# Second attention pass of a four-layer graph network: three pairs of PSUM banks for the sums, one bank for the scores with the turned one-hots, one for all small products

**Profiler page.** The page is one execution under the profiler, slowest core; times in us unless marked ns, Lnnn a source line. Parts: engine busy times, 40 slices in busy tenths (PEclk is TensorE's granted clock), DMA queues, the critical chain, the costliest instruction groups (busy, mean ns, idle before and its releaser), DMA issues. The chain is left out here.

```text
span 3375.3 us, 60092 instructions
## 1 busy us (share of the span) xinstructions
PE 2851.1 (84%) x15715; PEld 1807.1 (54%) x15715; DVE 2490.5 (74%) x6119; ACT 1937.3 (57%) x6284; POOL 2169.2 (64%) x2289
## 2 busy tenths in 40 slices
PE   5799889999989798688888695999999896889875
PEld 4666555555556454355555453677777653333332
DVE  8799789999977554699999743888888774444444
ACT  0478745555542354499999621888888753333333
POOL 1777667777767532677777365777777215777774
PEclk9999989999999899799999897999999996655665
DMA  5334478888870588888777555777777354333334
GB/s 176 104 100 127 121 249 263 263 263 263 264 186 31 182 322 353 266 258 250 243 234 235 146 172 185 228 230 231 232 232 232 82 234 145 104 103 102 103 104 104
DMA packets 260601, 651.41 MB, mean 193 GB/s; under 512 B 66781, under 2 KB 115626, under 8 KB 253498
## 3 DMA queue, kind: packets, MB, share of 16 engines
q0 software_dynamic: 141840, 474.50, 45.7%
q1 hardware_dynamic: 118442, 173.08, 15.7%
HBM read 505.42 MB, written 145.27 MB: 193 GB/s over the span
## 5 line engine op out<-in xcount | busy, mean ns | idle before, releaser
L2127 POOL DMA_INDIRECT a_rows<-table,met x568 | 549.9, 968 | 213.2 <-issue 137.5
L3705 PE MATMUL ps<-rows_in,hot_w 128*128 128x256 f32 x832 | 441.5, 641 | 103.7 <-ACT hot_w L3667 63.0
L1330 POOL DMA_INDIRECT rows_in<-table,met x416 | 412.1, 991 | 143.0 <-issue 101.7
L3655 POOL DMA_INDIRECT rows_in<-table,met x416 | 404.2, 972 | 144.1 <-issue 119.2
L3730 DVE TENSOR_TENSOR xs<-xs,ps 128x256 f32 x416 | 175.2, 421 | 302.3 <-PE ps L3705 299.6
L3705 PEld LDWEIGHTS ps<-rows_in,hot_w 128*128 128x128 f32 x832 | 194.0, 287 | 351.3 <-ACT hot_w L3667 196.8
L3667 ACT ACTIVATE hot_w<-hot,met 128x128 f32<-128x128 f32 x416 | 166.6, 401 | 372.0 <-PE ps L3705 347.8
L2605 PE MATMUL ps<-a_rows,a_hot 128*128 128x260 f32 x1136 | 318.1, 404 | 17.3 <-DVE acc L2611 13.0
L2611 DVE TENSOR_TENSOR acc<-acc,ps 128x520 f32 x416 | 287.2, 690 | 52.5 <-PE ps L2605 44.7
L833 POOL DMA_INDIRECT records<-rec,rows x241 | 260.7, 1082 | 87.6 <-issue 73.2
L2127 POOL DMA_INDIRECT xs<-table,met x264 | 255.8, 969 | 89.5 <-issue 63.1
(11 more groups left out here) (483 smaller groups left out, 6300.6 us busy)
## 6 DMA issues: line engine op xcount, KB each, us to landing
a_hot_t<-one_hots SPq DMA_DIRECT2D x104, 256.0 KB, 5.4
table<-stage SPq DMA_DIRECT2D x25, 1024.0 KB, 3.8
rows_in<-table,met POOLq DMA_INDIRECT x832, 3.7
one_hots<-hot_t SPq DMA_DIRECT2D x52, 256.0 KB, 3.1
dst_row<-slot_rows SPq DMA_DIRECT2D x51, 256.0 KB, 5.1
by_dst<-dst_rows SPq DMA_DIRECT2D x25, 512.0 KB, 5.7
by_dst<-lo_rows SPq DMA_DIRECT2D x24, 512.0 KB, 4.7
a_rows<-table,met POOLq DMA_INDIRECT x568, 3.9
```

The costliest lines, as they stand in the source:

```text
L1330: e.indirect_dma_start(self.rows[:, n % self.RING, 0:2 * D], None, self.table, bass.IndirectOffsetOnAxis(ap=self.b.met[:, n, R_SRC:R_SRC + ...
L2127: e.indirect_dma_start(self.row(n, 0, self.width), None, self.table, bass.IndirectOffsetOnAxis(ap=b.met[:, n, self.word:self.word + 1], ax ...
L3655: e.indirect_dma_start(self.rows[:, n % self.RING, :], None, self.table, bass.IndirectOffsetOnAxis(ap=self.b.met[:, n, R_REL:R_REL + 1], a ...
L3705: e.matmul(b.ps[:, n % self.BANKS, 0:D], self.hot_w[:, n % GRP_H, :], self.rows[:, n % self.RING, :], start=True, stop=True).then_inc(self ...
```

**Timings so far.**

- time of the kernel, median of 3 runs: 3377.0 us (3374.53 to 3379.68)
- the profiled execution's own time: 3377.95 us
- its span in the profile: 3375.3 us
- PE busy over the span: 2851.1 us (84%)
- DVE busy: 2490.5 us (74%)
- ACT busy: 1937.3 us (57%)
- POOL busy: 2169.2 us (64%)
- first and last sum product of the second attention pass: 2114.9 us, 2673.5 us

**Task.**

```python
# L2 of the reference, cut
h = einsum('ni,hio->nho', x, W)                 # 8 heads x 64
e = leaky_relu(s_src[src] + s_tgt[tgt], 0.2)    # a score per edge and head
m = segment_max(e, tgt)
ex = exp(e - m[tgt])
denom = segment_sum(ex, tgt)
out = segment_sum(h[src] * (ex / denom[tgt])[:, :, None], tgt).reshape(n, 512) @ Wo + bo
```

**Change tried.** The second attention pass gets three pairs of PSUM banks for the sums (banks 2 to 7) in place of two (banks 2 to 5). Bank 0 now holds both the fetched scores and, in its upper half, the turned one-hots, which had bank 1. Bank 1 now holds all small products of the chain and the two transposes of the score, which had banks 7 and 6. Waits keep reads and writes of the two shared banks apart: `bank_read` before a turn of one-hots, `casts_before` before a fetch, one on ScalarE's cast before the scores are read, one on `rescaled` before the transpose of the scores, and one on `below` before the scale's product. The fetches move from one pair of chunks in each of iterations 8 to 15 to two pairs in each of iterations 8, 11, 12 and 15; the transpose of the scores moves from iteration 3 to 4, the first scan from 4 to 5, and the second from late in 5 to early in 6. The first attention pass keeps its layout.

```diff
--- before.py
+++ after.py
@@ -2077,7 +2077,7 @@
         self.summed, self.added, self.rescaled = sem("summed"), sem("added"), sem("rescaled")
         self.prep = b.sem(f"{name}_constants")
 
-    HOTS = 6
+    HOTS, HOT_0, TURN_0 = 6, 0, 0
 
     STEPS = ("run", "most", "ends_in", "open", "ahead", "both", "picked", "edge", "most_1", "most_2", "fall", "below")
 
@@ -2136,7 +2136,7 @@
         e.wait_ge(*self.back.at(16))
 
     def unturned(self):
-        return self.b.ps[:, self.HOT, 0:GRP_H * P // 2].bitcast(BF16).rearrange("p (c q) -> p c q", c=GRP_H)
+        return self.b.ps[:, self.HOT, self.HOT_0:self.HOT_0 + GRP_H * P // 2].bitcast(BF16).rearrange("p (c q) -> p c q", c=GRP_H)
 
     def sync(self, e, beside=()):
 
@@ -2173,6 +2173,9 @@
         e.matmul(b.ps[0:R, self.SMALL, 32:32 + WIN], self.k1_t[:, :, :].rearrange("a k j -> a (k j)"), b.ident[0:WIN, 0:WIN],
                  start=True, stop=True).then_inc(self.prep, 1)
         e.wait_ge(self.prep, 3)
+
+    def bank_read(self, e, g):
+        pass
 
     def wait_hot(self, e, g):
 
@@ -2224,7 +2227,7 @@
             if at == here["run"]:
                 e.wait_ge(self.mask_in[w % 2], 16 * ((self.w0 + w) // 2 + 1))
                 e.wait_ge(self.turned, self.w0 + w + 1)
-                step("run", e.tensor_tensor_scan(self.run[:, :], mask(0), b.ps[0:R, self.TURN, 0:P], -BIG, ALU.add, ALU.max))
+                step("run", e.tensor_tensor_scan(self.run[:, :], mask(0), b.ps[0:R, self.TURN, self.TURN_0:self.TURN_0 + P], -BIG, ALU.add, ALU.max))
             if at == here["most"]:
                 after("run")
                 step("most", e.tensor_tensor_scan(self.most[:, ::-1], mask(1)[:, ::-1], self.run[:, ::-1], -BIG, ALU.add, ALU.max))
@@ -2262,7 +2265,7 @@
                 if w:
                     e.wait_ge(self.exped, self.w0 + w)
                 e.wait_ge(self.turned_back, self.w0 + w + 1)
-                step("below", e.tensor_tensor(self.below[:, :], self.score[:, w % 2, :], b.ps[:, self.BACK, 0:R], ALU.subtract))
+                step("below", e.tensor_tensor(self.below[:, :], self.score[:, w % 2, :], b.ps[:, self.BACK, self.TURN_0:self.TURN_0 + R], ALU.subtract))
 
         for ahead, pair in self.in_order(self.SCORES, 1):
             self.score_vector(e, 0, pair)
@@ -2328,6 +2331,7 @@
 
         def turn_hot(g):
 
+            self.bank_read(e, g)
             e.wait_ge(self.hot_made, self.c0 // GRP_H + g)
             for k in range(GRP_H):
                 n = g * GRP_H + k
@@ -2349,7 +2353,9 @@
             small = b.ps[:, self.SMALL, :]
             if i == self.TURNS["score"]:
                 e.wait_ge(self.scored, self.scored_by(w))
-                e.transpose(b.ps[0:R, self.TURN, 0:P], self.score[:, w % 2, :], b.ident[:, :]).then_inc(self.turned, 1)
+                if w and self.TURN == self.SMALL:
+                    e.wait_ge(self.rescaled, self.w0 + w)
+                e.transpose(b.ps[0:R, self.TURN, self.TURN_0:self.TURN_0 + P], self.score[:, w % 2, :], b.ident[:, :]).then_inc(self.turned, 1)
             if i == self.TURNS["ends"]:
                 e.wait_ge(self.chain, self.chained(w, "ends_in"))
                 e.matmul(small[0:H, 0:2 * WIN], self.of_head[:, :], self.ends_in[:, :, :].rearrange("r k a -> r (k a)"), start=True, stop=True).then_inc(self.ends_out, 1)
@@ -2358,13 +2364,15 @@
                 e.matmul(small[0:R, 64:64 + 2 * WIN], self.to_rows[:, :], self.both[:, :], start=True, stop=True).then_inc(self.spread, 1)
             if i == self.TURNS["back"]:
                 e.wait_ge(self.chain, self.chained(w, "most_2"))
-                e.transpose(b.ps[:, self.BACK, 0:R], self.most_2[:, :], b.ident[0:R, 0:R]).then_inc(self.turned_back, 1)
+                e.transpose(b.ps[:, self.BACK, self.TURN_0:self.TURN_0 + R], self.most_2[:, :], b.ident[0:R, 0:R]).then_inc(self.turned_back, 1)
 
         def scale_up(w):
 
             small = b.ps[:, self.SMALL, :]
             if w:
                 e.wait_ge(self.rescaled, self.w0 + w)
+            if self.TURN == self.SMALL:
+                e.wait_ge(self.chain, self.chained(w, "below"))
             e.wait_ge(self.kept_r, 2 * (self.w0 + w + 1))
             e.matmul(small[:, 128:128 + H], self.open_hot[:, :], self.diag[:, :], start=True, stop=False)
             e.matmul(small[:, 128:128 + H], self.other[0:1, :], b.ones[0:1, 0:H], start=False, stop=True).then_inc(self.scale_out, 1)
@@ -2524,12 +2532,13 @@
 class Attend2(Attend):
 
     name = "a2"
-    TURN, SMALL, BACK, HOT = 6, 7, 6, 1
-    SUMS = 2
+    TURN, SMALL, BACK, HOT = 1, 1, 1, 0
+    HOT_0, TURN_0 = BANK // 2, BANK // 2
+    SUMS = 3
     SCORES = {2: [(0, None)]}
-    FETCHES = {8 + k: [(1, k)] for k in range(WIN // 2)}
-    TURNS, HOT_AT, OTHER_AT = {"score": 3, "ends": 7, "spread": 10, "back": 13}, 2, 8
-    CHAIN = {"run": (4, True), "most": (5, True), "ends_in": (6, True), "ahead": (8, False), "both": (8, True), "picked": (11, True), "most_1": (12, True), "fall": (13, False), "below": (14, False)}
+    FETCHES = {8: [(1, 0), (1, 1)], 11: [(1, 2), (1, 3)], 12: [(1, 4), (1, 5)], 15: [(1, 6), (1, 7)]}
+    TURNS, HOT_AT, OTHER_AT = {"score": 4, "ends": 7, "spread": 10, "back": 13}, 2, 8
+    CHAIN = {"run": (5, True), "most": (6, False), "ends_in": (6, True), "ahead": (8, False), "both": (8, True), "picked": (11, True), "most_1": (12, True), "fall": (13, False), "below": (14, False)}
 
     def __init__(self, b, seg, own, acc, table, parts, x):
         super().__init__(b, seg, own, self.name, H2, acc, table, R_TWICE, G2 * GW2, parts, x, lent=12)
@@ -2537,6 +2546,16 @@
 
     def fetched_by(self, n):
         return (self.c0 + n) // 2
+
+    def casts_before(self, n):
+
+        now = [i for i, pairs in self.FETCHES.items() if (1, n % WIN // 2) in pairs][0] + (n // WIN - 2) * WIN
+        return max(0, (now + GRP_H - 1) // GRP_H + 1) if n >= WIN else 0
+
+    def bank_read(self, e, g):
+
+        now = g * GRP_H - GRP_H + 1
+        e.wait_ge(self.product, min(NW, now // WIN + (1 if now % WIN == 1 else 2)))
 
     def scored_by(self, w):
         return w + 1
@@ -2553,6 +2572,8 @@
             self.wait_hot(e, n // GRP_T)
             if n % WIN == 0 and n:
                 e.wait_ge(self.product, n // WIN)
+            if self.casts_before(n):
+                e.wait_ge(self.hot_made, self.c0 // GRP_H + self.casts_before(n))
         row = self.b.tile(self.parts, tile)
         k = n % WIN
         for p in range(3):
@@ -2565,6 +2586,8 @@
         for m in range(w * WIN, (w + 1) * WIN):
             e.wait_ge(self.seg.arrived[self.slot(m)], self.here(m))
         e.wait_ge(self.fetched, self.fetched_by((w + 1) * WIN))
+        if w:
+            e.wait_ge(self.hot_made, (self.c0 + (w - 1) * WIN) // GRP_H + 2)
         for k, m, s in self.pieces(w):
             last = e.tensor_tensor(self.scores_of(self.total, k, m), self.scores_of(self.b.ps[:, 0, 0:WIN * H2], k, m),
                                    self.weights(s, m), ALU.add)
@@ -2602,12 +2625,12 @@
 
     def sum_up(self, e, n, hot):
         for g in range(G2):
-            last = e.matmul(self.b.ps[:, 2 + 2 * (n % 2) + g, 0:GW2], hot, self.group(n, g), start=True, stop=True)
+            last = e.matmul(self.b.ps[:, 2 + 2 * (n % self.SUMS) + g, 0:GW2], hot, self.group(n, g), start=True, stop=True)
         return last
 
     def add_up(self, e, tile, n):
         both = tile.rearrange("p (g x) -> p g x", g=G2)
-        at = 2 + 2 * (n % 2)
+        at = 2 + 2 * (n % self.SUMS)
         return e.tensor_tensor(both, both, self.b.ps[:, at:at + G2, 0:GW2], ALU.add)
 
     def rescale(self, e, tile, scale):
```

**Effect.** Run time went up by 1.5%.

The changed kernel takes 3424.19 us (median of 6 runs, 3421.68 to 3430.31) against 3375.07 us for the kernel before; the ratio is 1.0147 with a 95% interval of 1.0134 to 1.0160. It is slower by about 49 us, where 3367 us had been forecast. The profiled execution has a span of 3422.6 us.

A forecast was written before the change was run, and what follows sets the result against it. The prediction took TensorE as the limit, its products busy 95.4 to 95.6 us of every 100. From 3377 us it took 11 for removed waits and added 1 for bank waits, giving 3367 us, range 3355 to 3379.

The forecast's parts named there:

- The change takes no product away, it can only fill TensorE's idle time.: Second attention pass: TensorE's products stay, only its idle 4.5 us in 100 can be filled, a ceiling of about 25 us.
- Removing the waits of the sums for the adds: Sum products no longer wait for the add that frees their banks: 55% of 19.7 us comes back, 11 us.
- the cut for the chain: TensorE still waits for the chain on VectorE at iterations 7, 10, 13, so only an estimated 55% comes back.
- the uncut 19.7 us: Sum products' wait for adds, 15.5 us in 440, scaled by 559/440 to the whole pass, before taking 55%.
- Added bank waits: Casts, fetches, turns and scores on shared banks: mostly met by existing waits, charged 0.04 us in 26 windows, 1 us.
- The stated way to the slower side: Shared banks: clumped fetches stop TensorE for a cast, VectorE idles; 0.35 us net per window, 9 us, 3386 us; slower: 0.12.

**Why the prediction was wrong.**

**The main cause.** The fetches of the destination scores were moved from six products at a time to twelve at a time, and that alone makes the kernel 51 us slower: the old kernel with only this line changed takes 3423.9 us against 3372.6 us, as much as the whole change (ratio 1.0151 against 1.0147). Each of these products takes its address from a register. The address operation (46 ns in the trace, 1248 of them) and, at chunks 0 and 8 of a window, a load of eight registers stand in TensorE's instruction stream. Twelve address operations take about 1.5 us of that stream wherever they stand. Six mostly fit behind a sum of 1.1 us that TensorE is still working on. Of twelve in a row, those that follow a register load (0.59 us, and 0.15 us for its own operation) have no head start, and in the windows read they took 1.49 to 1.74 us; twelve with a head start of 1.3 us took 0.45 us, as all do with a fixed address; twelve with no load ahead and a head start of 0.8 to 0.9 us took 0.76 to 1.10 us. So the pace is set by the address operations, and the load takes the head start away. Counted over the pass, a register address costs 51 ns a product in twelves and 10 ns in sixes, a difference of 52 us over the 1248 products. With fixed addresses, all fetches reading one tile, the places make no difference: 3358.0 us with two pairs of chunks at a time, 3360.4 us with one. What the register loads alone would cost, without the address operations, was not run.

The Trainium skill, page "Advanced Engine Details and Errata", section "Sequencer and Instruction Queues", says that engine instructions are pushed into the engine's queue while control instructions are executed by the sequencer itself, and others can be read and queued meanwhile. The trace agrees where there was a head start: the address operations of one burst ran from 2312.6 us on while their products stood behind a sum until 2313.9 us.

**"The change takes no product away, it can only fill TensorE's idle time."** This is the step that failed. It took TensorE's busy time as fixed. The products were the same, but a fetch product held TensorE for 92.9 ns after and 58.8 ns before, 42.6 us over 1248 products. Busy time went up from 95.6 to 97.1 us in 100 while fewer products ran. The price of moving the fetches was not in the sum at all. With the places alone changed it was 88.5 ns, with the clock at its full level, so the clock is not what made the fetches dear.

**Removing the waits of the sums for the adds: 11 us.** The wait went away as forecast, but the size was wrong where it could be measured. With the fetches spread under the same shared banks, the kernel with three pairs takes 3351.9 us and with two pairs 3389.2 us: 37 us. The forecast took the 15.5 us in 440 that the sum products waited, and cut it by 45% for the chain's waits. But only half of the 37 us shows as idle time of TensorE (16.9 us in 440 with two pairs, 3.6 with three); the other half is that each sum product holds TensorE for 267 ns instead of 278, with the weight loads of the sums idle for 6.0 us in 440 instead of 42.5. Nor do the runs bear out the cut for the chain: net of all added waits, the kernel with spread fetches gains 20.7 us on the one before, more than the uncut 19.7 us. Whether the pair would be worth 37 us with every bank unshared was not run.

**Added bank waits: 1 us.** Nothing measured speaks against this step, and its price alone was not isolated. The kernel with shared banks, spread fetches and two pairs is 16.6 us slower than before, which holds the bank waits, the later transposes and what the new places of the fetches cost; but a fetch product held TensorE for 74.3 ns there against 58.8 ns, 19 us over 1248 products, an estimate that leaves little for the bank waits. The Trainium skill, page "PSUM — Partial Sum Buffer", section "PSUM bank collisions raise a hardware error", asks that accesses of different engines to a bank be kept apart by semaphores; that is what these waits do, and no run here tried to leave them out.

**The stated way to the slower side.** It named fetches in clumps, and VectorE left idle behind them, and priced this at 9 us of loss. The clumps were the cause, and VectorE did wait up to 3.2 us at a time for the transpose behind them. But the reason given, the wait for a cast, was not it: without shared banks and without any such wait the clumps cost the same, and with fixed addresses the clumps and all the waits together take 3354.6 us, less than the kernel before.

**Where the third pair's gain went, and the clock.** The changed kernel is as slow as the old one with only the places changed (1.0147 against 1.0151), though that one still waits 15.9 us in 440 for the adds and the changed one does not. Part of the answer is the clock, which falls from 2.4 to 1.2 GHz nine times in the 440 us of the changed kernel, each time right behind a slow burst, and not at all there with only the places changed. The transposes of the score, one in each window, show what a fall costs, first in the changed kernel and then with only the places changed:

```profile
2303.68 0.27 PE L2358 MATMUL ps<-ident,a_score 128*128 128x128 f32 x1
2327.91 0.27 PE L2358 MATMUL ps<-ident,a_score 128*128 128x128 f32 x1
2351.21 0.27 PE L2358 MATMUL ps<-ident,a_score 128*128 128x128 f32 x1
```

```profile
2312.00 0.27 PE L2352 MATMUL ps<-ident,a_score 128*128 128x128 f32 x1
2335.70 0.27 PE L2352 MATMUL ps<-ident,a_score 128*128 128x128 f32 x1
```

The first window of the changed kernel here has a fall in it (at 2317 us) and takes 24.2 us, the second has none and takes 23.3 us; with only the places changed it is 23.7 us. Over the windows of the pass without its first two and last two, from sum product to sum product, the medians are 24.4 us with a fall (11 windows), 23.4 us without (11 windows) and, with only the places changed and no fall, 23.7 us. At about 1 us a fall and a dozen falls in the pass the clock costs some 12 us, an estimate, and takes back the 0.3 us a window (8 us over 26) that banks, waits and pair bring. So the falls are no part of what the places cost by themselves, but part of why the changed kernel is no better. Why those windows gain so little, when the pair is worth 37 us with the fetches spread, is not shown. The register work is not the whole reason: with fixed addresses and the same places, the kernel with three pairs and shared banks takes 3354.6 us and that with two pairs and the old banks 3358.0, again nearly the same.

**What to carry to other kernels.**

Before instructions are grouped, ask what each carries in the engine's own stream: a product with an address from a register is cheap only while enough work is queued ahead of it, so such products belong one small group behind each long product, above all after register loads. Busy time of the limiting engine is no constant; divide it by the count of instructions, in the rows of each line, before it is used as a floor. And the idle time of the products is not the whole price of a wait for free banks: look at the weight loads beside it, and at what one product of the sum takes.

**What the hardware showed that was not expected.**

Twelve 128x8 products with register addresses took between 0.45 and 1.74 us by their place in the stream; with fixed addresses 0.45 us in each place read. The fixed addresses made even the unchanged places 0.5% faster (0.9949, interval 0.9932 to 0.9965), so the register work of 1248 small products cost about 17 us even where it was spread. Address operations of fetches pass at one in about 0.12 us, so twelve take 1.5 us, and a load of eight registers takes 0.59 us in TensorE's stream. The third pair of banks took away 36.5 us of idle time of the weight loads in 440 us (42.5 - 6.0), three times the 11.8 us that the products waited for the adds, and made each sum product hold TensorE 11 ns less.
